# Two layers of attention and experts: the token's share multiplied on GpSimd, the upward product in one instruction

## The edit

From the second sequence on, and for every expert but the first, GpSimd multiplies the silu of the gate by the token's share, in place, 256 columns at a time with the share broadcast along the columns. VectorE then multiplies that and the upward projection in one instruction of 256 columns a half, where it had two of 128 with the share as a scalar for each partition. A new semaphore, `shared`, stands between the two. GpSimd's addition of the bias (`x1b`) goes from step `statistics1` to step `ranks1`, which on GpSimd comes between the two halves of the fifth expert; it is otherwise the same.

```diff
+        shared = sig("shared", 2 * (EXPERTS - 1))
 ...
             def expert_product(b, e, half):
-                dve.wait_ge(silu_done, at(silu_done, b, 2 * e + half + 1))
                 if e >= 2:
                     dve.wait_ge(hT_psum, at(hT_psum, b, e - 1))
+                if b and e:
+                    two = slice(2 * half, 2 * half + 2)
+                    dve.wait_ge(shared, at(shared, b - 1, 2 * (e - 1) + half + 1))
+                    nc.vector.tensor_tensor(hb[e % 2][:, two, :], sg[:, two, :],
+                                            gu_bank(e)[:, :].rearrange("p (t w) -> p t w", t=NB)[:, two, C:2 * C],
+                                            ALU.mult).then_inc(h_ready, 1)
+                    return
+                dve.wait_ge(silu_done, at(silu_done, b, 2 * e + half + 1))
                 for t in (2 * half, 2 * half + 1):
                     last = nc.vector.scalar_tensor_tensor(hb[e % 2][:, t, :], sg[:, t, :], wtok[:, t, e:e + 1],
                                                           gu_bank(e)[:, 256 * t + C:256 * t + 256], ALU.mult, ALU.mult)
 ...
+            def share_expert(b, e, half):
+                pool.wait_ge(silu_done, at(silu_done, b, 2 * e + half + 1))
+                if (e, half) == (1, 0):
+                    pool.wait_ge(weights_ready, at(weights_ready, b, 1))
+                two = slice(2 * half, 2 * half + 2)
+                nc.gpsimd.tensor_tensor(sg[:, two, :], sg[:, two, :], wtok[:, two, e:e + 1].broadcast_to([P, 2, C]),
+                                        ALU.mult).then_inc(shared, 1)
 ...
                 for name, b, k in active(i, j, following):
                     if name == "statistics1":
                         deviation(b, 1)
+                    elif name == "ranks1":
                         pool.wait_ge(x1_ready, at(x1_ready, b, 1))
                         if b:
                             pool.wait_ge(stored, at(stored, b - 1, 16))
                         nc.gpsimd.tensor_tensor(x1b[:, :, :], x1[:, :, :], bo1[:, :].unsqueeze(1).broadcast_to([P, NB, C]),
                                                 ALU.add).then_inc(x1b_ready, 1)
+                    elif name == "expert_mul0" and b and k[0]:
+                        share_expert(b, *k)
```

## What the kernel has to compute

```python
ff_gate = jax.lax.ragged_dot(sorted_tokens, we_gate, group_sizes)
ff_up = jax.lax.ragged_dot(sorted_tokens, we_up, group_sizes)
activated = jax.nn.silu(ff_gate) * ff_up
ff_out = jax.lax.ragged_dot(activated, we_down, group_sizes)
ff_out = ff_out * sorted_weights[:, None]
```

## The kernel as it stood

| what | before |
|---|---|
| median of 3 runs | 659.07 us (657.35 to 660.85) |
| the profiled execution: its time, its span | 658.38 us, 656.7 us |
| mean granted TensorE clock | 0.927 |
| TensorE matmuls, busy | 543.1 us (83%) |
| TensorE weight loads | 352.1 us (54%) |
| VectorE | 452.9 us (69%) |
| ScalarE | 272.0 us (41%) |
| GpSimd | 118.6 us (18%) |

### Profiler output for the unedited kernel

How to read it: one execution, slowest core, us unless ns; L and a number is a source line. 1 busy time by engine, 2 the same in 40 slices (tenths; PEclk the granted TensorE clock), 3 DMA queues, 4 the chain that set the end, 5 groups by cost and what they waited for, 6 DMA issues and landing times.

```text
span 656.7 us, 11602 instructions
## 1 busy us (share of the span) xinstructions
PE 543.1 (83%) x4469; PEld 352.1 (54%) x4469; DVE 452.9 (69%) x1148; ACT 272.0 (41%) x508; POOL 118.6 (18%) x214
## 2 busy tenths in 40 slices
PE   4895887897899798897898897997898795768686
PEld 3685335675556346675556345775556253445443
DVE  3798694689776685689866795589855555677541
ACT  4421583440343586440333694440343691311332
POOL 2600261000200163000200263000200362000200
PEclk9998597999899899999999899899999797866797
DMA  6510103033000104032000103032000000040000
GB/s 193 137 42 19 49 1 96 1 106 83 3 3 2 51 1 114 1 106 83 3 4 1 52 1 113 1 106 67 3 4 1 4 1 17 24 148 2 1 4 16
DMA packets 19830, 27.31 MB, mean 42 GB/s; under 512 B 3008, under 2 KB 18880, under 8 KB 19008
## 3 DMA queue, kind: packets, MB, share of 16 engines
q1 hardware_dynamic: 17664, 25.54, 13.2%
q10 hardware_dynamic: 2112, 1.05, 0.6%
HBM read 18.25 MB, written 7.93 MB: 40 GB/s over the span
## 4 chain that ended last, share of the span: by engine, by line
PE 50%; DVE 28%; ACT 8%; issue 8%; DMA 3%; POOL 1%; SPq 1%; DVEq 0%; ACTq 0%; POOLq 0%
PE o_ps L848 5%; DVE negm L1419 5%; PE gu_ps L763 4%; DVE negm L1342 4%; PE scores L831 4%; PE o_ps L1010 3%; PE scores L981 3%; PE o_ps L1016 2%; PE y_ps L782 2%; PE gu_ps L690 2%; PE scores L809 2%; PE scores L964 2%; PE scores L969 2%; ACT probs L1663 2%; ACT probs L1626 2%
## 5 line engine op out<-in xcount | busy, mean ns | idle before, releaser
L1807 POOL TENSOR_SCALAR_AFFINE_SELECT probs<-probs 128x128 f32<-128x128 f32 (+2 forms) x176 | 70.0, 405 | 138.1 <-ACT probs L1626 133.3
L1626 ACT ACTIVATE probs<-scores 128x512 f32<-128x512 f32 (+1 forms) x176 | 84.5, 574 | 18.0 <-PE scores L831 17.9
L1663 ACT ACTIVATE probs<-scores 128x1024 f32<-128x1024 f32 x44 | 44.5, 1024 | 80.5 <-PE scores L985 71.9
L1342 DVE TENSOR_REDUCE negm<-scores 128x1 f32<-128x512 f32 (+3 forms) x113 | 69.8, 665 | 11.3 <-PE scores L811 10.7
L1419 DVE TENSOR_REDUCE negm<-scores 128x4 f32<-128x768 f32 (+1 forms) x56 | 54.2, 992 | 16.1 <-PE scores L969 15.1
L763 PE MATMUL gu_ps<-wgu,xnT 128*128 128x256 f32 x224 | 60.1, 391 | 1.2 <-issue 1.2
L1833 POOL TENSOR_TENSOR probs<-probs,const 128x1024 f32<-128x1024 f32 x8 | 18.9, 2383 | 223.4 <-ACT probs L1663 223.4
L831 PE MATMUL scores<-qs,ks 99*128 99x512 bf16 (+3 forms) x256 | 51.0, 329 | 8.6 <-DVE kparts L1267 4.7
L848 PE MATMUL o_ps<-probs,vaug 128*16 128x128 f32 (+3 forms) x512 | 49.7, 486 | 1.7 <-ACT oraw L1582 1.2
L1611 ACT ACTIVATE sg<-gu_ps 128x256 f32<-128x256 f32 x56 | 21.5, 384 | 66.6 <-PE gu_ps L763 64.2
L964 PE MATMUL scores<-mask_qk,constb 128*128 128x384 bf16 (+1 forms) x112 | 42.3, 378 | 3.9 <-DVE negm L1419 3.7
(11 more groups left out here) (226 smaller groups left out, 1088.5 us busy)
## 6 DMA issues: line engine op xcount, KB each, us to landing
dq<-qparts SPq DMA_DIRECT2D x8, 384.0 KB, 2.5
qs<-dq SPq DMA_DIRECT2D x8, 384.0 KB
dk<-kparts SPq DMA_DIRECT2D x4, 528.0 KB, 2.9
ks<-dk SPq DMA_DIRECT2D x4, 528.0 KB
qs<-dq SPq DMA_DIRECT2D x8, 256.0 KB
dk<-kparts SPq DMA_DIRECT2D x4, 384.0 KB, 2.5
ks<-dk SPq DMA_DIRECT2D x4, 384.0 KB
ks<-dk SPq DMA_DIRECT2D x4, 352.0 KB
```

Source lines behind the costliest of these rows:

```text
L1342: nc.vector.tensor_reduce(negm[0][:, qb, heads[0]:heads[0] + k], src, AX.X, ALU.max, negate=True).then_inc(max_done[0], 1)
L1626: nc.scalar.activation(half_probs(n)[:, 0:w], score_banks[n % 4][:, 0:w], ACT.Exp, scale=SCALE).then_inc(exp_done[0], 1)
L1663: nc.scalar.activation(probs[n % RING][:, :], scores[SCORE_TILES1.index(("exp1", n)) % 2][:, :], ACT.Exp, scale=SCALE).then_inc(exp_done[1 ...
L1807: nc.gpsimd.affine_select(diagonal, diagonal, [[0, len(heads)], [1, P]], ALU.is_ge, 0.0, base=0, channel_multiplier=-1).then_inc(later_zer ...
```

## A guess before measuring

The prediction took VectorE to bound the kernel where its products and ranking interleave. It charged 2.4, 0.5 and 0.3 us per sequence, 3 x 3.2 = 9.6 us, taken as 9 us: 668 us, range 655 to 678 us.

## Timing with the edit

The edit cost 1.4% of the run time.

| | before | after |
|---|---|---|
| median | 659.07 us (657.35 to 660.85) | 667.34 us (664.07 to 673.42) |
| ratio, 95% interval | | 1.0142 (1.0095 to 1.0190) |
| span of the profiled execution | 656.7 us | 663.7 us |
| VectorE busy | 452.9 us | 451.8 us |
| GpSimd busy | 118.6 us | 146.7 us |

A forecast was written before the change was run, and what follows sets the result against it.

The forecast's parts named there:

- The wide product saves 0.16 us a half, 6.7 us at most: VectorE, 42 halves from the second sequence on: one 256-column product, 0.44 us, replaces two of 128 columns, 0.60 us a pair.
- GpSimd's product takes some 0.63 us: GpSimd, between gate and VectorE's product: the added 256-column multiplication, sized from an addition over 512 columns that took 1262 ns.
- The longer link costs 0.5 us, once a sequence: Gate to VectorE's product: the first product of a sequence starts later, charged at 0.5 us per sequence.
- the other halves hide behind TensorE: Expert halves beyond the five charged in each sequence: claimed to hide behind TensorE, with no charge.
- GpSimd's reading holds up VectorE's ranking: Ranking of the keys on VectorE: held up by GpSimd's 0.63 us, net 0.47 us per half, five halves, 2.4 us per sequence.
- The moved addition costs 0.3 us a sequence: GpSimd's bias addition, moved to the ranking: charged at 0.3 us per sequence.

## Afterwards

### Why the prediction was right

The forecast was 668 us, slower, in a range from 655 to 678 us; 667.34 us was measured. The number and the direction were right, but the cost was put in the wrong place.

**The main cause of the loss is the longer link from the gate to the product.** Where the chain of waits passes from ScalarE's gate to VectorE's product, the product started 0.02 to 0.03 us after the gate before the change. With GpSimd's multiplication in between it starts 0.79 us after (0.82 us at one place). The chain passes there 10 times in three sequences where it had passed 3 times. The 7.9 us of these ten passes are a bound and not the account of the loss of 8.27 us (667.34 - 659.07), for the product behind each is 0.19 us shorter, and a part of a late start can fall into time in which VectorE waited anyway.

The account is read from VectorE's first stretch of experts that the change touches, from GpSimd's step for the deviation to the last of the turned masks. It took 38.88 us before and takes 41.82 us after, 2.94 us more, at a granted TensorE clock of 1.00 in both. The link less the shorter products takes 1.87 us of this: 0.58 us ahead of the ranking (0.77 us of later start less 0.19) and 1.29 us behind it, where none of VectorE's instructions is longer than before. The ranking, in which VectorE never waits, is 1.66 us longer. Of that 1.0 us is the moved addition's, which gives back 0.59 us in the normalisation. The other 0.66 us are GpSimd's multiplication holding up VectorE, net of the shorter products.

Three runs bear this out. With the addition at its old step and the rest of the change in place the kernel took 669.44 us, 1.0154 of before. With that and the product taking the gate directly, while GpSimd multiplies tiles that nothing uses (the share is left out), it took 658.90 us, 1.0013 of before (0.9974 to 1.0053): the loss is there only where the product waits for GpSimd. This pair doesn't part the wait from the hold-up that it brings, since the ranking was then no longer held up either (6.29 us, against 7.08 us with the wait and 6.44 us before). With the old products and only a GpSimd memset of 0.69 us that each product had to wait for, the kernel took 668.93 us, 1.0138 of before. The memset held up some instructions too, by 1.25 us of the 4.39 us that the stretch lost; 2.39 us of them lie behind the ranking, where nothing was held up.

Step by step:

- *The wide product saves 0.16 us a half, 6.7 us at most.* The size was right: 0.42 us where 0.44 us was estimated, so 0.19 us a half. Most of it lies off the path. With the wide product alone, the share left out, the kernel took 658.81 us, 0.9986 of before (0.9963 to 1.0008), and the trace shows 0.87 us a sequence of the 2.7 us by which its 14 products are shorter.
- *GpSimd's product takes some 0.63 us.* Right: 0.61 us in most cases, 0.67 us on average.
- *The longer link costs 0.5 us, once a sequence; the other halves hide behind TensorE.* This is the term that was too small: 1.87 us in the first stretch, with the shorter products already taken off. The chain passes through the link three or four times a sequence: at the first product behind the values, in one sequence behind the ranking, at the split of the keys, and at the last expert. In all but the last, what is late behind the product is not TensorE's work but VectorE's own next instruction. The two handovers, 0.16 us together, weren't in the sum at all. The halves within the ranking did hide, behind VectorE's own work.
- *GpSimd's reading holds up VectorE's ranking, net 0.47 us in five halves, 2.4 us a sequence.* This was taken as the larger price and is the smaller one, 0.66 us net in the ranking. Beside GpSimd's product the ranking's instructions do grow, and a GpSimd product of the same size that nothing waits for, beside the old products, cost 663.51 us, 1.0054 of before. Where the wide product took the gate, the same work on GpSimd cost 0.67 us in the stretch and nothing that the kernel's time shows. How much it costs depends on which VectorE instruction it meets.
- *The moved addition costs 0.3 us a sequence.* In the first stretch it is 0.4 us: the last ranking instruction lost 1.0 us (0.35 to 1.35 us) and the normalisation gained 0.59 us (2.05 to 1.46 us). But moving it back gains nothing, for at its old step, with GpSimd's product behind it, it holds up the normalisation as much (669.44 us).
- *Not in the prediction:* behind the ranking TensorE waited 1.74 us, and in two of three sequences its granted clock then fell, to 0.53 for some 3.5 us in one of them, close to 1.2 GHz. With the addition at its old step that wait was 0.73 us and the clock behind it stayed at 1.00 in all three, and the kernel was no faster, so this is not the main cause. How much it adds to the change was not settled.

That the number came so close is luck in part: a term put too high (2.4 us for the hold-up, 0.66 us measured) and one put too low (0.5 us for the link, 1.87 us measured) nearly balance. The 0.5 us for the link and the 0.3 us for the addition stood there without a working, and the sum of 9.6 us was taken as 9 us without a reason. About 3 us in each sequence was forecast, and 2.94 us is what the trace shows at full clock.

### What to carry to other kernels

An operation handed to an idle engine in the middle of a chain can cost its duration and two handovers (here 0.63 + 0.16 us) wherever the chain passes, while the engine that it was taken from gains only where others, or its own later work, wait for it. Count those passes in the chain of waits stage by stage, not the busy shares: VectorE was 69% busy, and 42 shorter products on it bought nothing measurable. Leave out the wait and keep the work, and add the wait with other work: that pair of runs shows whether the wait makes the loss. It doesn't part the wait from contention by itself, because a wait also changes which instructions meet. For that, compare the lengths of the neighbours' instructions, and read the wait's price in a stretch where none of them has grown.

### What the runs showed of the hardware

- In these traces a GpSimd operation held up VectorE or not by the kind of both. Beside GpSimd's addition, which reads, a ranking instruction with two inputs in SBUF took 1.35 us instead of 0.35 us; beside a memset of 0.69 us one of the same form kept its 0.35 us, while a one-input instruction of 128 columns went from 0.29 to 0.59 us. The Trainium skill, page "SBUF — State Buffer", section "Who interferes with whom", states this: two SBUF inputs contend with a GpSimd instruction that reads SBUF, not with one that only writes it, and a `tensor_scalar` can contend in a mode that takes the shared port. By that rule, the trace agrees in both cases.
- It also goes the other way: in the run with idle tiles and the wide product GpSimd's multiplication took 0.99 us at one place of each sequence, instead of 0.61 us, beside an instruction of VectorE's split of the queries that had started 0.17 us ahead of it:

```profile
279.74 0.69 DVE L1271 TENSOR_TENSOR qparts<-qf,qparts 128x512 bf16<-128x512 f32 x1
279.91 0.99 POOL L1827 TENSOR_TENSOR idle_out<-idle_in,idle_share 128x256 f32<-128x256 f32 x1 [1.21 <-ACT sg L1621]
```

- After the same wait of 1.73 to 1.74 us for the ranking TensorE's granted clock fell in two sequences (0.53 in one window of 3.5 us) and stayed at 1.00 in one.
- A step moved to a later place in an engine's list wasn't later in time where nothing between the two places made the engine wait: the addition moved alone started 0.98 us after the start of the deviation, as before.
